# Early-fusion transformer block on 8 cores: the sums of squares of both groups of images are taken in turn, the second group's on the other half of TensorE's columns

**Profiler page.** The page is one execution under the profiler, slowest core; times in us unless marked ns, Lnnn a source line. Parts: engine busy times, 40 slices in busy tenths (PEclk is TensorE's granted clock), DMA queues, the critical chain, the costliest instruction groups (busy, mean ns, idle before and its releaser), DMA issues.

```text
span 91.5 us, 1836 instructions; the slowest of 8 cores (90.9 to 91.5 us)
## 1 busy us (share of the span) xinstructions
PE 84.4 (92%) x711; PEld 72.5 (79%) x711; DVE 52.0 (57%) x129; ACT 35.6 (39%) x91; POOL 25.0 (27%) x68
## 2 busy tenths in 40 slices
PE   4999799877999999999999999989899999999980
PEld 4999679667679766556879899886899997999960
DVE  4394476854578942999969725368484364600040
ACT  1300002880286159113444780626729224362200
POOL 5997063069800008950030002002100021000000
PEclk9999999999999999999999999999999999999999
DMA  1999999934765367600000000000000000020002
GB/s 30 296 193 282 277 287 236 220 103 110 172 143 137 84 154 170 143 0 7 0 0 0 7 4 0 7 0 0 0 0 0 7 0 0 0 86 0 0 0 102
DMA packets 3736, 7.46 MB, mean 81 GB/s; under 512 B 992, under 2 KB 1680, under 8 KB 3728
## 3 DMA queue, kind: packets, MB, share of 16 engines
q1 hardware_dynamic: 3312, 7.12, 30.5%
q10 hardware_dynamic: 416, 0.23, 1.0%
HBM read 4.02 MB, written 0.43 MB: 49 GB/s over the span
## 4 chain that ended last, share of the span: by engine, by line
PE 60%; DMA 12%; DVE 11%; ACT 6%; SPq 4%; issue 2%; POOL 1%; DVEq 0%; ACTq 0%
DMA raw<-w_all 12%; PE banks L1013 10%; PE banks L999 9%; PE banks L942 7%; PE banks L929 5%; PE banks L870 4%; PE banks L872 3%; PE banks L871 3%; PE banks L963 3%; PE banks L854 3%; PE banks L899 3%; DVE nb L645 3%; PE banks L912 2%; PE banks L820 2%; ACT v L450 2%
## 5 line engine op out<-in xcount | busy, mean ns | idle before, releaser
L626 DVE TENSOR_REDUCE bounds<-banks 91x8 f32<-91x512 f32 (+1 forms) x18 | 11.5, 679 | 3.8 <-PE banks L872 3.7
L680 DVE TENSOR_TENSOR h<-banks,h 128x384 f32<-128x384 f32 (+2 forms) x7 | 2.9, 440 | 11.2 <-PE banks L1013 8.8
L999 PE MATMUL banks<-qk_hi,up_hi 128*128 128x256 f32 (+1 forms) x36 | 8.9, 320 | 0.0
L793 PE MATMUL banks<-qk_lo 128*128 128x256 f32 x40 | 7.7, 361 | 1.3 <-DVE qk_lo L702 1.3
L327 POOL TENSOR_TENSOR var_eps<-bn_mv,ln_eps 128x1 f32<-128x1 f32 (+2 forms) x6 | 1.4, 227 | 25.7 <-DVE bn_mv L577 25.6
L793 PEld LDWEIGHTS banks<-qk_lo 128*128 128x128 f32 x40 | 7.1, 262 | 1.3 <-DVE qk_lo L702 1.3
L870 PE MATMUL banks<-proj_hi,qk_hi 128*91 128x512 f32 (+1 forms) x18 | 7.3, 404 | 0.1
L872 PE MATMUL banks<-proj_hi,qk_lo 128*91 128x512 f32 (+1 forms) x18 | 7.1, 393 | 0.0
L871 PE MATMUL banks<-proj_lo,qk_hi 128*91 128x512 f32 (+1 forms) x18 | 7.1, 392 | 0.0
L942 PEld LDWEIGHTS banks<-context,qp 128*68 128x68 f32 x96 | 6.3, 142 | 0.9 <-issue 0.8
L942 PE MATMUL banks<-context,qp 128*68 128x34 f32 x96 | 6.3, 227 | 0.5 <-ACT context L473 0.5
(11 more groups left out here) (115 smaller groups left out, 190.8 us busy)
## 6 DMA issues: line engine op xcount, KB each, us to landing
stack<-qk_hi SPq DMA_DIRECT2D x16, 102.0 KB, 2.2
front<-front_x SPq DMA_DIRECT2D x3, 320.0 KB, 5.7
stack<-qk_lo SPq DMA_DIRECT2D x8, 102.0 KB, 2.2
w_sb<-w SPq DMA_DIRECT2D x1, 576.0 KB, 9.1
second<-x_second SPq DMA_DIRECT2D x1, 384.0 KB, 10.3
raw<-w_all SPq DMA_DIRECT2D x1, 384.0 KB, 11.4
raw<-w_all SPq DMA_DIRECT2D x2, 192.0 KB, 9.8
raw<-w_t SPq DMA_DIRECT2D x1, 384.0 KB, 7.8
```

The lines of the kernel that those rows point to most:

```text
L626: nc.vector.tensor_reduce(bounds[g][0:rows, t].rearrange("p (s h) -> p s h", s=2)[:, :, heads], banks[0:rows, dash_bank(g, n)].rearrange(" ...
L793: nc.tensor.matmul(banks[:, 7, 0:2 * P], warm[:, 0:P], warm, start=True, stop=True)
L999: last = nc.tensor.matmul(banks[:, UP_BANKS[g][c % ahead], 0:FFN_TOKENS[g]], wt, x, start=(n == 0), stop=(n == 4))
```

**Old kernel.**

| what | value |
|---|---|
| median of 3 runs (lowest to highest) | 94.03 us (93.93 to 94.1) |
| profiled execution, its own time | 93.47 us |
| its span on the slowest core | 91.5 us |
| busy: TensorE matmul, VectorE, ScalarE, GpSimd | 84.4, 52.0, 35.6, 25.0 us |
| TensorE busy from 33.70 to 41.50 | 7.45 of 7.80 us, granted clock 1.00 |
| VectorE, `nb` cast (L645) | starts 37.89, takes 2.42 us |
| VectorE, second part of `nb` (L647) | starts 40.34, takes 0.43 us |
| VectorE, group 1's next maxima (L626) | start 40.80 |
| GpSimd, clearing of `context` (L421) | starts 38.67, takes 1.48 us |

**Task.**

```python
def softmax_kernel(data, proj, is_query):
    data_normalizer = data.shape[-1] ** (-0.25)
    ratio = proj.shape[0] ** (-0.5)
    data_dash = jnp.einsum('bhsd,md->bhsm', data_normalizer * data, proj)
    diag = 0.5 * data_normalizer ** 2 * jnp.sum(data * data, axis=-1, keepdims=True)
    if is_query:
        stab = jnp.max(data_dash, axis=-1, keepdims=True)
    else:
        stab = jnp.max(data_dash, axis=(-2, -1), keepdims=True)
    return ratio * (jnp.exp(data_dash - diag - stab) + EPS)
...
h = _L0_tok_ref(x, L0_tok_W, L0_tok_b)
h = jnp.concatenate([h, txt], axis=1)
h = h + _L0_attn_ref(_layernorm(h, axis=-1), ...)   # qp, kp = softmax_kernel(q), softmax_kernel(k)
h = h + _L0_ffn_ref(_layernorm(h, axis=-1), ...)
```

**Patch.** The two groups' sums are now issued alternately, chunk by chunk, at the place where group 0's alone stood. Group 1's matmuls write partitions 64 to 127 of bank 6, and ScalarE copies from there. Group 1's old place and its wait for the copy of group 0's sums are gone. The number and size of the instructions stay the same.

```diff
             def copy_diag(g):
                 act.wait_ge(diag_mm[g], 1)
-                nc.scalar.activation(diag[g][:], banks[0:2 * QUAD, DIAG_BANK, 0:GT], ACT.Copy).then_inc(diag_ready[g], 1)
+                nc.scalar.activation(diag[g][:], banks[g * 2 * QUAD:(g + 1) * 2 * QUAD, DIAG_BANK, 0:GT], ACT.Copy).then_inc(diag_ready[g], 1)
...
-                last = nc.tensor.matmul(banks[0:2 * QUAD, DIAG_BANK, 0:GT], diag_w[:, c], qk_sq[g][:, c],
+                last = nc.tensor.matmul(banks[g * 2 * QUAD:(g + 1) * 2 * QUAD, DIAG_BANK, 0:GT], diag_w[:, c], qk_sq[g][:, c],
                                         start=(c == 0), stop=(c == CHUNKS - 1), skip_group_check=True)
...
             pe.wait_ge(v_ready[1], 2)
             for c in range(CHUNKS):
-                diag_of(0, c)
+                for g in range(GROUPS):
+                    diag_of(g, c)
             pe.wait_ge(qk_lo_ready[1], CHUNKS)
             transpose_bounds(0)
             for n in range(1, 5):
                 dash(1, n)

-            pe.wait_ge(diag_ready[0], 1)
-            for c in range(CHUNKS):
-                diag_of(1, c)
             pe.wait_ge(proj_ready, 3)
             pe.wait_ge(sel_ready, 16 * 4)
             pe.wait_ge(v_ready[1], CLEARED - 1)
             features_k(0, 0)
```

**Effect.** The kernel now needs 1.5% more time.

| | before | after |
|---|---|---|
| median (lowest to highest, 4 runs each) | 94.06 us (93.93 to 95.64) | 95.62 us (95.29 to 95.97) |
| ratio, 95% interval | | 1.015 (1.0109 to 1.0191) |
| spans of the 8 cores, profiled execution | 90.9 to 91.5 us | 90.3 to 93.6 us |
| mean granted clock of a core, lowest | 0.999 | 0.981 |
| TensorE busy on the slowest core | 84.4 us | 84.2 us |

The kernel became 1.5% slower, beyond the top of the forecast range (94.6 us). The medians are of all runs, the ratios leave out slow ones (mostly those over 1.5% above the fastest of their kernel), and the counts of cores leave out three runs in which two to four cores of one die had mean clocks under 0.89: one with the dummy matmuls, one of the kernel before with the early clearing and one of the kernel before.

The account below looks back on a forecast made before the run. The prediction took the chain from ScalarE's copies through VectorE's making of nb as the bound, not TensorE. TensorE's saving of about 1.35 us became an equal wait, sum 0, perhaps 0.1 us lost: 94.05 us, range 93.75 to 94.6 us.

Parts of the forecast that it names:

- Halves of the columns overlap; the twelve take about seven slots: Sums on TensorE: column halves work two instructions at once, so twelve alternating matmuls take about seven slots of 0.24 us.
- The chain through `nb` keeps its times: ScalarE's copies to VectorE's making of nb: times unchanged, nb still near 40.8, though transposes come one slot later.
- TensorE saves time, but waits for `nb` that much longer: TensorE ahead of group 0's features: saves about 1.35 us, waits for nb that much longer.
- The sum is 0: Whole kernel: TensorE's saving and longer wait cancel, with perhaps 0.1 us lost by the shorter slack.
- The strongest way to slower is that the halves don't overlap, 94.6 us: Sums on TensorE: group 0's last instruction 0.96 us later, copy 0.55 us late; chance of slower by over 0.2%: 0.28.
- The cast takes 2.42 us: VectorE's making of nb: the cast alone takes 2.42 us beside GpSimd's work, in the chain TensorE waits for.

**Why the prediction was wrong.**

The kernel went from 94.06 to 95.62 us because its change leaves TensorE idle for 1.8 us while it waits for VectorE, and on some cores the granted clock falls from 2.4 to 1.2 GHz behind this idle stretch. On the slowest core the stage after the wait, from the first features that need the exponent's bound `nb` to the first matmuls of the context, took 6.93 us instead of 5.32, so 1.61 us went there, and eight cores need only one such core to be late. With eight dummy matmuls in the hole, and all else as changed, the kernel took 93.58 us beside 94.02 us of the kernel before, and in none of 72 core records (one core in one run) was the mean clock under 0.99, which is what "fallen" means below.

- **"Halves of the columns overlap; the twelve take about seven slots": right.** Twelve instructions took 1.67 us where six had taken 1.59. The seven slots would have been 6 x 0.24 + 0.39 = 1.83 us, a little too long; the transposes came 0.07 us later and not one slot, 0.24 us. The Trainium skill ("TensorE: Matmul & The Clock Gate", Part 3: Packing small matmuls) says that small matmuls whose outputs lie in different column groups run concurrently; the trace agrees, with 1.67 us instead of 2 x 1.59.
- **"The chain through `nb` keeps its times": right.** The features that need `nb` started 7.05 us after the sums, before the change 7.06 us.
- **"TensorE saves time, but waits for `nb` that much longer": right, with the size a little under.** The wait grew by 1.79 - 0.20 = 1.59 us; 1.35 us was forecast.
- **"The sum is 0": this step failed.** The longer wait was priced at 0 because it ended at the same moment; it cost 1.61 us on the slowest core. What the engine had been doing in it, group 1's sums, was what held the clock up. The longest waits that TensorE had in the kernel before were 1.3 us and 1.2 us, and its mean clock was 0.999 or 1.000 on all cores, so the rows of before didn't show what 1.8 us would do. The kernel's own dummy matmuls, called `keep_clock`, were a hint that idle time was guarded against elsewhere. The Trainium skill (same page, Part 1: The HAM clock gate) puts it as "the default state is throttled, and activity releases the throttle". The trace agrees: behind the wait the clock fell to 0.50 on three cores of eight in the profiled execution.
- **"The strongest way to slower is that the halves don't overlap, 94.6 us": the wrong rival.** They overlapped, and the loss was larger and lay elsewhere. (Its sum also took ScalarE as free only at 35.77, while the trace of before has the copy start at 35.65, so the rival's delay would have been 0.67 us and not 0.55.) With only the second group's sums moved to the upper half, in their old place, the kernel took 94.10 us beside 94.02. With group 1's sums left out altogether, so that the hole was there without any second half, it took 94.86 us although work was missing, and 21 of 72 core records had a fallen clock, against 1 of 192 of the kernel before.
- **"The cast takes 2.42 us" was taken from one core for all.** In the same execution before, cores 4 and 5 had it at 0.99 us. In the profile of the changed kernel the two cores with the short cast wait only 0.36 and 0.39 us for `nb`, keep their clock, and start the features 5.6 us after the sums instead of 6.7. With GpSimd's clearing of `context` moved into its idle time, out of the cast's way, this held on all cores, and the changed kernel took 92.96 us beside 94.02.

What stays open: why, among cores with the same wait of about 1.8 us, some fall and others don't. In the profile of the changed kernel it was three of six, in a second profile of it none of two, in the one with group 1's sums left out two of six. Nor was any wait between 0.4 and 1.8 us tried at this place, so the length at which the clock begins to fall isn't known.

**What to carry to other kernels.**

When work is taken off an engine that then waits for another, ask how long it will stand idle and look at the granted clock of each core, not only at the chain that ended last. Shorten what is waited for together with the work that is removed, or leave something in the hole: here the first gave 92.96 us and dummy matmuls 93.58 us, both beside 94.02 us of the kernel before, and the bare hole 95.62 us beside 94.06. On eight cores a fall that hits one core in four (30 of 120 core records) still sets the time of nearly every run (14 of 15 had at least one such core), so read the records of all cores and the median of all runs, and not one profile.

**What the runs showed of the hardware that had not been expected.**

- A wait of 1.8 us was enough for the granted clock to fall to 0.50, and not every time: the mean clock of a core was under 0.99 in 30 of 120 core records of the changed kernel (10 of 32 and 20 of 88), which include the cores whose wait was short. With the wait at about 0.4 us or less it fell in none of 104 (72 with dummy matmuls, 32 with GpSimd's clearing of `context` moved ahead). Without the hole it fell rarely, in 1 of 192 core records of the kernel before.
- VectorE's cast has two lengths, 0.99 and 2.42 us, from the same start. On core 1 of the changed kernel it starts at 38.30, while GpSimd is still on the weights until 39.14 (36.96 + 2.18), and ends at 40.72, just behind the end of the clearing (39.08 + 1.49 = 40.57). On core 3 it ends at 39.29, and there the clearing takes longer, 1.64 us:

```profile
36.96 2.18 POOL L398 TENSOR_TENSOR up_lo<-raw,up_hi 64x384 fp32r<-64x384 f32 x2 [0.37 <-ACT up_hi L499]
39.08 1.64 POOL L421 MEMSET context<- 128x816 f32 x2
```

  It looks as if the two took turns, and as if either could come first when the work on the weights ends. The changed kernel with the clearing moved ahead fits this (0.99 or 1.00 us on all eight cores); which rule picks the first was not tried.
